# Graph attention and experts: the sums of each window of 32 nodes kept in SBUF by ScalarE

## The diff under test

A buffer `g.fin` of 128 x (196 x 65) values in SBUF takes the place of `acctab`. In each quad ScalarE reads the four window numbers into registers and copies the state of each step to its window's place; a later step of the same window overwrites an earlier one. The store, the table `lasttab`, and the loads of the sums in post are gone; post forms all reciprocals of the denominators at its start. To make room, temporary buffers of setup, nodes and edges move into the half of `g.we` that is lent, which now begins behind the second expert (`SPARE`): the weights of two experts, not four, load in setup, the next two at the start of post by SyncE. SyncE also loads the first two chunks of post's inputs at the end of the edge stage; before, ScalarE loaded one there and one in post. `g.far` is computed from `g.fresh`.

```diff
+EARLY = E // 2 - 2
+SPARE = EARLY * WREC
 # setup
-            sp.wait_ge(last_ok, 1)
-            sp.dma_start(a["lasttab"].rearrange("(p c) -> p c", p=P), lasti[:]).then_inc(last_out, 16)
-            sp.wait_ge(last_out, 16)
-            sp.dma_start(g.lastreg[0:1, :], a["lasttab"][0:NWIN].rearrange("(o n) -> o n", o=1)).then_inc(tables_in, 16)
...
-            link(v.tensor_scalar(g.far[:], hit[:], FAR, None, ALU.mult))
...
-            for e in range(E // 2):
+            for e in range(EARLY):
                 load_w(act, a, g, e)
 # edges, SyncE
-            @quads
-            def store(t):
-                b = t.slot % 4
-                sp.wait_ge(den_ok, t.n + 1)
-                sp.sem_inc(sp_seen, 1)
-                sp.wait_ge(acc_ok, t.n * 4 + 5)
-                sp.sem_inc(sp_seen, 1)
-                sp.dma_start(a["acctab"][:, bass.ds(t.n * (4 * VW), 4 * VW)], acc[b][:].rearrange("p s e -> p (s e)")).then_inc(acc_out[b], 16)
-
             def body(t):
-                quads(load_dt)(t)
-                quads(load_q)(t)
-                store(t - 7)
-            walk(sp, 0, LAST + 7, body, period=8, head=1, tail=7)
...
+                load_dt(t)
+                load_q(t)
+            walk(sp, 0, LAST, body, period=8, head=1)
+            for c in two:
+                sp.wait_ge(av_ok, (QUADS - 5, QUADS)[c])
+                load_own(sp, a, g, c, g.own_in[c])
+                load_x1(sp, a, g, c, g.x1_in[c])
+                load_xb(sp, a, g, c, g.xb_in[c])
 # edges, VectorE
-                wait(v, acc_out[b], t.turn * 32 + t.slot // 4 * 16)
+                wait(v, fin_ok, t.n * 4 - 12)
 # edges, ScalarE
+            def windows_of(t):
+                act.wait_ge(den_ok, t.n + 1)
+                return four_values(nc, g.wreg[0:1, bass.ds(t.n * 4, 4)], NWIN - 1, mybir.EngineType.Activation)
+
+            def keep(t, i, window):
+                if i == 0:
+                    act.wait_ge(acc_ok, t.n * 4 + 5)
+                wait(act, fin_ok, t.n * 4 + i)
+                act.activation(g.fin[:, bass.ds(window * VW, VW)], acc[t.slot % 4][:, i, :], ACT.Copy).then_inc(fin_ok, 1)
...
             def body(t):
-                quads(r_of)(t + 2)
+                done = t - 5
+                windows = windows_of(done) if real(done) else None
+                for h in two:
+                    if real(t + 2):
+                        r_of(t + 2, h)
+                    if windows:
+                        keep(done, h, windows[h])
                 quads(w_of)(t - 2)
+                if windows:
+                    keep(done, 2, windows[2])
                 quads(weights)(t)
+                if windows:
+                    keep(done, 3, windows[3])
 # post
-            for n in range(AHEAD):
-                load_sums(n)
+            for e in range(EARLY, E // 2):
+                load_w(sp, a, g, e)
             for r in range(ROUNDS):
-                if AHEAD + r < NT:
-                    load_sums(AHEAD + r)
...
+            def dens():
+                v.tensor_scalar(rden[:], st[:, :, HD], 0.5, None, ALU.max).then_inc(den_ok, 1)
+                v.tensor_scalar(none[:], st[:, :, HD], 0.0, None, ALU.is_equal).then_inc(den_ok, 1)
+                v.wait_ge(den_ok, 1)
+                v.reciprocal(rden[:], rden[:]).then_inc(den_ok, 1)
+                v.wait_ge(den_ok, 3)
```

More of the change, by code:

```diff
@@ L63 @@
 SHARED = E // 2 * WREC
+EARLY = E // 2 - 2
+SPARE = EARLY * WREC
+SLOT = 4 * ROW
 def wait(eng, sem, value):
@@ L121, in walk, with four_values @@
         body(Step(0, n, period))
-def four_values(nc, row, largest):
+def four_values(nc, row, largest, engine=mybir.EngineType.SP):
     return nc.values_load_multi_w_load_instructions(
-        row, engines=[mybir.EngineType.SP], min_val=0, max_val=largest,
+        row, engines=[engine], min_val=0, max_val=largest,
         skip_runtime_bounds_check_because="the stage that makes the table keeps it in the range")[1]
@@ L170, in load_w, with part_of @@
                   a["W2"][e, :, :].rearrange("(c p) n -> p c n", p=P)).then_inc(g.w_in[e], 16)
+def part_of(g, at, shape, dt=F32):
+    n = math.prod(shape)
+    view = g.we[:, at:at + (n // 2 if dt == BF16 else n)]
+    if dt != F32:
+        view = view.bitcast(dt)
+    if len(shape) == 2:
+        return view.rearrange("p (a b) -> p a b", a=shape[0])
+    if len(shape) == 4:
+        return view.rearrange("p (a b c d) -> p a b c d", a=shape[0], b=shape[1], c=shape[2])
+    return view.rearrange("p (a b c) -> p a b c", a=shape[0], b=shape[1]) if len(shape) == 3 else view
 def rows(ap, first, count):
@@ L180, in setup @@
     relw = sb("relw", [P, P])
-    left = [sb(f"left{i}", [P, P]) for i in range(2)]
-    penf = sb("penf", [P, 2, HEADS, WIN])
+    left = [part_of(g, SPARE + 10 * D + i * P, [P]) for i in range(2)]
+    penf = part_of(g, SPARE + 11 * D, [2, HEADS, WIN])
     qcol = sb("qcol", [P, KD])
-    qwide = sb("qwide", [P, KD, P])
+    qwide = part_of(g, SPARE + 12 * D, [KD, P])
     bqc = sb("bqc", [P, KD])
-    bkv = sb("bkv", [P, 2 * D])
+    bkv = part_of(g, SPARE + 13 * D, [2 * D])
     cq = sb("cq", [P, KD])
[L188 to L192, removed]
+    first, firstw = (part_of(g, SHARED + i * P * SPC, [ET - 1], I32) for i in range(2))
+    key, keyj = (part_of(g, SHARED + (2 + i) * P * SPC, [ET - 1]) for i in range(2))
+    hit, wf = (part_of(g, SHARED + (4 + i) * P * SPC, [SQ]) for i in range(2))
+    wrow = part_of(g, SHARED + 6 * P * SPC, [SQ], I32)
+    near, srcf = (part_of(g, SHARED + (7 + i) * P * SPC, [SPC, P]) for i in range(2))
+    rec = part_of(g, SHARED + 9 * P * SPC, [SPC, 3 * P], I32)
+    tri, ones = part_of(g, SPARE + 15 * D, [P]), part_of(g, SPARE + 15 * D + P, [P])
     sno = sb("sno", [P, SPC])
-    wno = sb("wno", [P, 2])
     jf = sb("jf", [P, SPC])
@@ L197, in setup @@
     wi = sb("wi", [P, SPC], I32)
[L198 to L201, removed]
     pno, rmi = sb("pno", [P, 1], I32), sb("rmi", [P, 1], I32)
-    rec = sb("rec", [P, SPC, 3 * P], I32)
     w32 = sb("w32", [P, SPC])
-    near, srcf = (g.we[:, SHARED + i * SPC * P:SHARED + (i + 1) * SPC * P].rearrange("p (c e) -> p c e", c=SPC) for i in range(2))
     rec8 = sb("rec8", [P, SPC // 4, 2, 2, 2, P], I8)
@@ L255, in _ @@
             sp.wait_ge(dt_out, 16 * SPRAY)
-            sp.wait_ge(tables_in, 48)
+            sp.wait_ge(tables_in, 32)
         @block.gpsimd
@@ L272, in _ @@
             link(pool.memset(g.ident[:], 0.0))
-            link(pool.memset(g.tri[:], 1.0))
+            link(pool.memset(tri, 1.0))
             link(pool.memset(penf[:], FAR))
@@ L276, in _ @@
                                     pattern=[[-1, P]], channel_multiplier=1))
-            link(pool.affine_select(out=g.tri[:], in_=g.tri[:], compare_op=ALU.is_gt, fill=0.0, base=0,
+            link(pool.affine_select(out=tri, in_=tri, compare_op=ALU.is_gt, fill=0.0, base=0,
                                     pattern=[[1, P]], channel_multiplier=-1))
@@ L290, in _ @@
             v.memset(g.pen[:], 0.0).then_inc(zeroed, 1)
-            v.memset(g.ones[:], 1.0).then_inc(zeroed, 1)
+            v.memset(ones, 1.0).then_inc(zeroed, 1)
             v.memset(g.eps[:], EPS).then_inc(zeroed, 1)
@@ L300, in _ @@
             v.wait_ge(first_in, 16)
-            v.wait_ge(g.gp, 12)
+            v.wait_ge(g.gp, 11)
+            v.tensor_copy(g.tri[:], tri)
+            v.wait_ge(zeroed, 3)
+            v.tensor_copy(g.ones[:], ones)
             link(v.tensor_single_scalar(firstw[:], first[:], 5, ALU.arith_shift_right))
@@ L337, in _ @@
                                  hit[:].rearrange("p (q c) -> p q c", c=4), FLOOR, None, ALU.mult))
-            for c in range(2):
-                link(v.tensor_scalar(hit[:, 0:STEPS], wf[:, 0:STEPS], wno[:, c:c + 1], -1.0, ALU.is_le, ALU.add, accum_out=lastf[:, c:c + 1]))
-            v.tensor_copy(lasti[:], lastf[:]).then_inc(last_ok, 1)
             v.wait_ge(recs_in, 16 * SPC)
@@ L383, in nodes @@
     four = range(4)
-    xin = [sb(f"xin{i}", [P, D]) for i in four]
-    x1s = [sb(f"x1s{i}", [P, D]) for i in four]
+    xin, x1s = ([part_of(g, SHARED + (4 * k + i) * D, [D]) for i in four] for k in range(2))
     stats = [sb(f"stats{i}", [P, 6]) for i in four]
@@ L389, in nodes @@
     rs = [sb(f"rs{i}", [P, 1]) for i in four]
[L390 to L393, removed]
+    xT = [part_of(g, SHARED + (8 + i) * D, [KD, P]) for i in four]
+    kv = [part_of(g, SHARED + (12 + 2 * i) * D, [ROW]) for i in four]
+    qo = [part_of(g, SHARED + (20 + 2 * i) * D, [WPT, 2, 2, WIN]) for i in four]
+    xo = [part_of(g, SHARED + (28 + 2 * i) * D, [2, D]) for i in four]
     spare = sb("spare", [SLOTS // 512, 512, LINE])
@@ L578, in edges @@
     two, four, eight = range(2), range(4), range(8)
-    kv = [g.we[:, SHARED + i * 4 * ROW:SHARED + (i + 1) * 4 * ROW].rearrange("p (c r) -> p c r", c=4) for i in eight]
+    kv = [part_of(g, SHARED + i * SLOT, [4, ROW]) for i in eight]
     dt = [sb(f"dt{i}", [P, 2, 2 * P], I8) for i in four]
```

(127 more changed lines are left out.)

26 lines of the change are left out of this document (7 added, 19 removed).

## The program it belongs to

```python
h = layernorm(x)
enh = h + 0.1 * query_emb
Q, K, V = (enh @ Wq + bq), (enh @ Wk + bk), (enh @ Wv + bv)      # 4 heads of 64
scores = einsum("ehd,ehd->eh", Q[dst], K[src] + 0.2 * rel_w[edge_type][:, None, :]) / 8
w = softmax of scores over the edges of each dst
agg = segment_sum(w[:, :, None] * V[src], dst)
msgs = where(deg > 0, agg, V)
x = x + layernorm(msgs @ Wo + bo + h) * gamma + beta
t = layernorm(x)
p2, e2 = top_k(softmax(t @ Wr + br), 2)                          # weights normalised
x = x + sum over the two experts of weight * (gelu((t * ln_g[e] + ln_b[e]) @ W1[e] + b1[e]) @ W2[e] + b2[e])
```

## Where the time went without the edit

| | |
|---|---|
| time, median of 3 runs | 2575.85 us (2575.02 to 2577.55) |
| the profiled execution | 2575.26 us, span 2573.4 us |
| busy share of the span | PE 79%, PEld 65%, DVE 60%, ACT 46%, POOL 57% |
| edge stage, first to last gather | 256.7 to 1491.4 us |
| HBM read, written | 406.00 MB, 100.60 MB |

### Profiler output for the unedited kernel

The page is one execution under the profiler, slowest core; times in us unless marked ns, Lnnn a source line. Parts: engine busy times, 40 slices in busy tenths (PEclk is TensorE's granted clock), DMA queues, the critical chain, the costliest instruction groups (busy, mean ns, idle before and its releaser), DMA issues. The chain is left out here.

```text
span 2573.4 us, 79883 instructions
## 1 busy us (share of the span) xinstructions
PE 2041.1 (79%) x23367; PEld 1662.5 (65%) x23368; DVE 1555.2 (60%) x4748; ACT 1174.8 (46%) x4615; POOL 1471.6 (57%) x1414
## 2 busy tenths in 40 slices
PE   1887677777777777777777746672999999999997
PEld 0554565655565556555655534461999999999997
DVE  4443688888888888888888856571333333333332
ACT  0554455555555555555555526670333333333332
POOL 2332777777777777777777710563444444444443
PEclk9999899999999999999999978875999999999999
DMA  7676999999999999999999987953322222222221
GB/s 238 219 256 227 283 297 300 299 300 299 300 299 299 300 299 301 300 299 299 299 299 300 300 203 163 195 130 125 69 38 39 36 36 38 38 38 37 36 38 27
DMA packets 489448, 507.96 MB, mean 197 GB/s; under 512 B 135640, under 2 KB 407769, under 8 KB 489207
## 3 DMA queue, kind: packets, MB, share of 16 engines
q0 software_dynamic: 102208, 286.18, 37.6%
q1 hardware_dynamic: 364150, 197.57, 27.6%
q10 hardware_dynamic: 22976, 23.07, 3.0%
HBM read 406.00 MB, written 100.60 MB: 197 GB/s over the span
## 5 line engine op out<-in xcount | busy, mean ns | idle before, releaser
L655 POOL DMA_INDIRECT g_we<-kvtab,g_idx x980 | 937.4, 957 | 315.4 <-issue 297.0
L1550 ACT ACTIVATE experts_hT<-experts_ph,experts_gb 128x128 f32<-128x128 f32 x840 | 239.2, 369 | 504.4 <-PE experts_ph L1575 504.4
L1464 POOL DMA_INDIRECT out<-experts_y,experts_to x105 | 250.0, 2381 | 373.3 <-DVE experts_y L1510 355.1
L1575 PE MATMUL experts_ph<-experts_xT,experts_w1t 128*128 128x128 f32 x3360 | 395.4, 276 | 0.0
L725 ACT ACTIVATE edges_prT<-edges_ppT 128x512 f32<-128x512 f32 x245 | 146.3, 597 | 540.0 <-PE edges_ppT L804 540.0
L1575 PEld LDWEIGHTS experts_ph<-experts_xT,experts_w1t 128*128 128x128 f32 x3360 | 386.8, 193 | 0.1
L1586 PE MATMUL experts_py<-g_we,experts_hT 128*128 x1680 | 380.2, 379 | 1.0 <-issue 0.8
L733 ACT ACTIVATE edges_pr<-edges_psc,edges_nm 128x128 f32<-128x128 f32 x980 | 346.2, 365 | 8.7 <-DVE edges_nm L678 8.6
L769 PE MATMUL edges_prel<-edges_oh,g_relp 64*128 64x256 bf16 x1470 | 124.3, 274 | 284.0 <-DVE edges_oh L669 279.5
L1586 PEld LDWEIGHTS experts_py<-g_we,experts_hT 128*128 128x128 f32 x1680 | 311.2, 190 | 39.5 <-issue 1.6
L705 DVE TENSOR_TENSOR edges_kT<-edges_pk,edges_rt 128x512 f32<-128x512 f32 x490 | 316.1, 686 | 25.1 <-PE edges_pk L782 9.9
(11 more groups left out here) (189 smaller groups left out, 2784.1 us busy)
## 6 DMA issues: line engine op xcount, KB each, us to landing
edges_q<-qtab SPq DMA_DIRECT2D x980, 64.0 KB
acctab<-edges_acc SPq DMA_DIRECT2D x245, 130.0 KB
g_we<-W ACTq DMA_DIRECT2D x16, 1024.0 KB, 14.3
edges_dt<-dts SPq DMA_DIRECT2D x245, 64.0 KB
g_we<-kvtab,g_idx POOLq DMA_INDIRECT x980
xx<-nodes_xo SPq DMA_DIRECT2D x49, 256.0 KB, 2.2
kvtab<-nodes_kv SPq DMA_DIRECT2D x49, 256.0 KB, 2.6
qtab<-nodes_qo SPq DMA_DIRECT2D x49, 256.0 KB, 2.8
```

The costliest lines, as they stand in the source:

```text
L655: pool.indirect_dma_start(out=kv[n % 8][:, i, :], out_offset=None, in_=a["kvtab"], in_offset=bass.IndirectOffsetOnAxis(ap=g.idx[:, 4 * n + ...
L1464: pool.indirect_dma_start(out=a["out"], out_offset=bass.IndirectOffsetOnAxis(ap=to[t.slot][:, 0:1], axis=0), in_=y[t.slot][:], in_offset=N ...
L1550: last = act.activation(hT[b][:, m, :], ph[b][j][:, m % 4, :], ACT.Gelu, bias=gb[t.slot % 4][:, 2 * KD + m:2 * KD + m + 1])
L1575: last = nc.tensor.matmul(ph[b][j][:, m % 4, :], w1t[b][:, c * H + m * P:c * H + (m + 1) * P], xT[b][:, c, :], start=(c == 0), stop=(c == ...
```

## Expected

GpSimd's gathers were taken to pace the edge stage, so the gain lay in the node update: 2576 us less 54.5 of waits, plus 5 given back, less 6 in setup, gave 2520 us, range 2496 to 2545.

## Measured

Faster: a run takes 2.3% less time than it did.

The changed kernel takes 2515.64 us (median, 2515.15 to 2517.10) beside 2575.43 us of the kernel before: the ratio is 0.9768, with a 95% interval of 0.9756 to 0.9779, so it is about 60 us faster. The profiled execution has a span of 2512.8 us beside 2573.4 us.

What follows compares the result with a forecast made beforehand.

Steps and rivals of the forecast that it cites:

- The size of the gain: Whole kernel: 2576 - 54.5 + 5 - 6 = 2520 us, chance 0.88 faster, most of it in the node update.
- waits 54.5 us for the sums to come back from DRAM: Node update: VectorE's wait for sums from DRAM, 54.5 us, vanishes entirely once the sums stay in SBUF.
- The edge stage: Edges: GpSimd's four gathers pace each quad at 5.04 us; dropping the 130 KB store leaves the stage as long.
- ScalarE's price: Edge stage: four copies at 0.25 us plus 0.61 us reading window numbers, together 1.6 us a quad on ScalarE.
- The room they were held against: Edge stage: ScalarE idles 2.2 us a quad ahead of its copy of the transposed weights.
- The way to the slower side: Edge stage: ScalarE's copies cost 2.6 us a quad, 0.4 over its idle time; 98 us more, 2618 us; slower 0.08.
- The weights: Node update: two experts' weights now load there and, with other remaining waits, may give back about 5 us.
- the 5 us given back: Node update: about 5 us lost again to two experts' weights loading there and remaining waits, such as TensorE's.
- VectorE's wait for TensorE: Node update: a remaining wait of 10.9 us, counted among the sources of about 5 us given back.
- Setup: Setup: loses a DRAM round trip and 4 MB of early weights; allowed 6 us gain, an estimate.

## Review

### Why the time was right, and which steps were not

**The main cause.** The change made the kernel 60 us faster, 53 of them in the node update, and 47 of these 53 because SyncE no longer issues 196 loads of sums there. In the kernel before, these loads, with the reading of their numbers between them, occupied SyncE for 122 us of about 170, and the stores and loads of inputs that stood behind them in program order came late. With these loads alone left out, and nothing else changed, the kernel took 2529.9 us in place of 2577.8. With the loads kept but nobody waiting for them it took 2574.0 us, and with the same number of loads cut to an eighth of the packets, again with no wait, 2568.6 us. The wait (4 us) and the packets (some 5 us more) were not the limit; the engine that issues the loads was. Leaving the loads out also leaves out the reading of their numbers, so the two are not told apart.

**The size of the gain** was forecast as the 54.5 us that VectorE waited for the sums, less about 5 us given back by weights that now load there and by waits that remain, and 6 us in setup, for which no row was given: 2520 us, measured 2515.6. The number held, but the step behind it, that VectorE "waits 54.5 us for the sums to come back from DRAM", named the place where the delay showed and not its cause. Had the change only made the sums arrive without a wait and kept the 196 issues, the same sum would have promised 50 us and the runs show 4. The wait's length was close to the gain because the change took away the issues together with the wait, which the forecast did not reckon with: in that the number was lucky. The forecast read the wait's name and did not add up SyncE's rows.

**The edge stage** was said to be paced by GpSimd, which issues the gathers of a quad (four steps) in 5.04 us, so that leaving out the 130 KB store of a quad's sums would not shorten it. That holds: 1234.7 us before, 1235.8 us after, with the DMA share down from 0.95 to 0.89.

**ScalarE's price** for keeping the sums was put at 1.6 us a quad, 1.0 us for four copies and 0.61 us for reading the window numbers. It was 0.4 us. A copy does last 257 ns, but what follows it starts about 0.15 us after it, and one of the four falls into a pause that was there before; the numbers are read with no gap. Both were taken as times in a row. The room they were held against, 2.2 us, was right, and the conclusion with it.

**The way to the slower side** was that copies and waits would cost more than ScalarE's room. With every copy made twice, each waiting for the one before, this happened: 0.39 us for each further copy, and a quad of 5.16 us where GpSimd needs 5.04. That kernel took 2744 us, though, and 171 of the 228 us over the changed kernel were something the forecast did not think of: ScalarE's loop body, eight quads long, had grown by 32 copies and their waits, and its instructions were loaded again as the loop ran. With half the body and all the copies it took 2573 us. The Trainium skill, "Runtime: NRT & Kernel Launch", section "Instruction fetch mechanics", says that a taken branch whose target is no longer held forces a fetch before execution can go on; the halts of 4.7 and 3.0 us and the 224 packets of instruction loads, 54 with the short body, agree with it.

**The weights** of two experts, which now load in the node update, were named first among the sources of the 5 us given back; moved to its end they changed nothing that can be seen (2516.4 us beside 2515.6). That part of the term was zero, and VectorE's wait for TensorE, the other one named, did not stay at 10.9 us but fell to 5.0. The node update came out 53.3 us shorter where the forecast's terms give 49.5.

**Setup** was allowed 6 us, for a round trip through DRAM that falls away (the table of each window's last step was stored and loaded back) and for 4 MB less of early weights. The first gather comes 6.0 us earlier (250.7 us, not 256.7), but mostly for a third reason. In the kernel before, the round trip stands ahead of the stores of one-hot data on SyncE, and VectorE's last instruction for these data starts at 42.14 us (rows of SyncE's timeline, and one of VectorE's):

```profile
37.62 0.34 SPq L247 DMA_DIRECT2D lasttab<-setup_lasti  x1
42.14 0.43 DVE L350 CAST setup_rec<-setup_rec 128x512 int8<-128x512 int32 x1
43.95 0.24 SPq L249 DMA_DIRECT2D g_lastreg<-lasttab  x1
44.23 10.59 SPq L253 DMA_DIRECT2D dts<-setup_rec  x16
```

In the kernel after, both come earlier:

```profile
38.80 0.43 DVE L354 CAST setup_rec<-g_we 128x512 int8<-128x512 int32 x1
39.26 10.59 SPq L259 DMA_DIRECT2D dts<-setup_rec  x16
```

The stores start 5.0 us earlier. VectorE's work for the table and for `g.far`, which is gone, accounts for 3.3 us of that; the forecast did not name it, so that its 6 us were met is luck. The round trip, which held the stores until 44.23 us when their data were ready at 42.57, accounts for the other 1.7 us. GpSimd begins the nodes 13.1 us behind the stores' start in both kernels: 4 MB less of early weights shows nothing there. The last 1.0 us comes between that and the first gather and was not looked into.

Two rests stay open. Leaving the loads out does not give 6.6 us of the node update; the traces suggest, and no run isolates, that some 4.5 us of them come from ScalarE no longer issuing inputs at its start, where VectorE's longest wait for the first projection is 2.4 us and not 6.9, and that some 2 us belong to the filling of buffers in the kernel without the loads. The experts' stage, whose code is the same, was 3.3 us shorter for a reason that no run shows.

### What to carry to other kernels

When an engine waits for many small transfers, add up the rows of the engine that issues them before calling it a wait for memory: in this node update 196 issues, with the reading of their addresses, filled 122 of 170 us, and taking away the wait (4 us), or the wait and seven eighths of the packets (8 us), did little where taking away the issues gave 48. To price small operations on an engine that works without gaps, look at the distance of the starts in the timeline, not at their lengths, and ask whether each waits for the one ahead. When operations are added to the body of an unrolled loop, look at the packets of the instruction queue as well: here 32 more copies a turn, with their waits, brought halts that cost more than the copies.

### What the runs showed of the hardware

- An issue of a DMA on SyncE with an address from a register took 0.33 us at the least and 1.88 us for four in a row when each moved 128 rows of 260 bytes, and 0.32 and 1.81 us when each moved 16.
- A ScalarE copy of 128 x 65 values lasts 257 ns; the next independent instruction starts about 0.15 us after it, and a copy that waits for the copy ahead of it adds 0.39 us.
- Reading four numbers into ScalarE's registers left no gap in the changed kernel; with every copy made twice a gap of 0.34 us stands at its place, which may be the reading.
- A loop body of ScalarE with eight quads of doubled copies took 171 us more than one with four, over 29 turns, with halts of 2 to 5 us and 224 packets of instruction loads in place of 54.
- GpSimd's gathers of 128 rows kept their 1.26 us each, with the DMA engines at 0.95 or at 0.89.
